# Feed-forward part in the attention block, with its weight splits moved and b2 added by VectorE

## The diff under test

The feed-forward block is taken apart into five functions, one for each engine, which are called at the end of each engine's program in the heads' block. TensorE waits for VectorE's last output operation, and for each token group for its merged tiles; SyncE starts its loads after the last context rows are ready. The memory of the feed-forward part is laid out first and freed, and the heads' memory takes the same place. The splits of the down and up weights move into head 7's output stage, after its step 5 of 0 to 15. GpSimd adds the up bias of the first two groups right after merging, makes the mask, and adds the up bias of the other two after the last low part of z. The additions of `b2` move from GpSimd to VectorE. The bodies not shown are as before.

```diff
@@ heads' block, end of each engine's program
                     sp.dma_start(ln_g[:, b], L1_cond_ln_g[one[b], :].broadcast_to([P, D])).then_inc(lng_in, 16)
+                feed_forward_sp(sp, one)
...
                     merge_outputs(b)
+                feed_forward_pool(pool)
...
                 for i in range(1, 2 * NT):
                     output(i)
+                feed_forward_pe(pe)
...
                 for i in range(1, 2 * NT):        # ScalarE
                     output(i)
+                    if i == 5:
+                        act.wait_ge(down_in, 16 * B)
+                        nc.scalar.activation(down_hi[:], down_raw, ACT.Copy).then_inc(wsplit_hi, 1)
+                        act.wait_ge(up_in, 16 * B)
+                        nc.scalar.activation(up_hi[:], up_raw, ACT.Copy).then_inc(wsplit_hi, 1)
+                feed_forward_act(act)
...
                 for i in range(1, 2 * NT):        # VectorE
                     output(i)
+                    if i == 5:
+                        dve.wait_ge(wsplit_hi, 1)
+                        nc.vector.tensor_tensor(down_lo[:], down_raw, f32(down_hi[:]), ALU.subtract).then_inc(
+                            wsplit_lo, 1)
+                        dve.wait_ge(wsplit_hi, 2)
+                        nc.vector.tensor_tensor(up_lo[:], up_raw, f32(up_hi[:]), ALU.subtract).then_inc(wsplit_lo, 1)
+                feed_forward_dve(dve)
@@ SyncE, feed-forward part
-        with nc.Block() as block:
-            @block.sync
-            def _(sp):
-                one = [bass.ds(sp.value_load(ids[0:1, 1, b:b + 1], min_val=0, max_val=NPROF - 1), 1) for b in range(B)]
+        def feed_forward_sp(sp, one):
+            sp.wait_ge(ctx_done, GB * B)
@@ GpSimd, feed-forward part
-                nc.gpsimd.memset(mask[:], 0.0).then_inc(mask_one, 1)
-                pool.wait_ge(mask_one, 1)
-                nc.gpsimd.affine_select(out=mask[:], ...).then_inc(mask_done, 1)
-                pool.wait_ge(upb_in, 16 * B)
-                for g in range(NG):
-                    rows = slice(g * GT, (g + 1) * GT)
-                    nc.gpsimd.tensor_tensor(normed[:, rows, :], acc[:, rows, :], up_b..., ALU.add).then_inc(accup_done, 1)
-                pool.wait_ge(lnb_in, 16 * B)
-                add_b(0)
-                pool.wait_ge(ffnb_in, 16 * 3)
-                pool.wait_ge(x_ready, XU)
-                pool.wait_ge(accup_done, NG)
-                for g in range(NG):
-                    rows = slice(g * GT, (g + 1) * GT)
-                    nc.gpsimd.tensor_tensor(acc[:, rows, :], acc[:, rows, :],
-                                            b2_row[:, :].unsqueeze(1).to_broadcast([P, GT, D]),
-                                            ALU.add).then_inc(resid_done, 1)
-                add_b(1)
+            pool.wait_ge(out_merged, NT)
+            pool.wait_ge(upb_in, 16 * B)
+            for g in range(GB):
+                add_up_bias(g)
+            nc.gpsimd.memset(mask[:], 0.0).then_inc(mask_one, 1)
+            pool.wait_ge(mask_one, 1)
+            nc.gpsimd.affine_select(out=mask[:], ...).then_inc(mask_done, 1)
+            pool.wait_ge(z_lo_done, NG)
+            for g in range(GB, NG):
+                add_up_bias(g)
+            pool.wait_ge(lnb_in, 16 * B)
+            for b in range(B):
+                add_b(b)
@@ TensorE, feed-forward part
             def inputs(g):
+                pe.wait_ge(out_merged, (g + 1) * GT)
                 for c in range(DC):
                     transposes("x", g, c, [acc[:, g * GT + n, c * P:(c + 1) * P] for n in range(GT)], x_ready)
...
+            pe.wait_ge(out_done, 2 * NT)
             for kind, i in order:
                 work[kind](i)
@@ ScalarE, feed-forward part
             tokens("x", 1, x_ready, x_hi)
-            act.wait_ge(down_in, 16 * B)
-            nc.scalar.activation(down_hi[:], down_raw, ACT.Copy).then_inc(wsplit_hi, 1)
             tokens("x", 2, x_ready, x_hi)
             tokens("x", 3, x_ready, x_hi)
-            act.wait_ge(up_in, 16 * B)
-            nc.scalar.activation(up_hi[:], up_raw, ACT.Copy).then_inc(wsplit_hi, 1)
@@ VectorE, feed-forward part
+            def residual(g):
+                rows = slice(g * GT, (g + 1) * GT)
+                dve.wait_ge(x_ready, XU)
+                dve.wait_ge(accup_done, NG)
+                nc.vector.tensor_tensor(acc[:, rows, :], acc[:, rows, :],
+                                        b2_row[:, :].unsqueeze(1).to_broadcast([P, GT, D]),
+                                        ALU.add).then_inc(resid_done, 1)
...
             tokens("x", 1, x_hi, x_lo)
-            split_down()
             tokens("x", 2, x_hi, x_lo)
             tokens("x", 3, x_hi, x_lo)
-            split_up()
...
             hidden(0)
             tokens("n", 1, n_hi, n_lo)
             statistics(2)
             statistics(3)
+            residual(0)
+            residual(1)
             normalise(2)
             normalise(3)
             block_diagonal(1)
             output(0)
             hidden(1)
+            residual(2)
+            residual(3)
             tokens("n", 2, n_hi, n_lo)
             tokens("n", 3, n_hi, n_lo)
```

More of the change, by code:

```diff
@@ L103, in build @@
         lng_in = sem("lng_in")
+        tail = ExitStack()
+        LORA = HID // D
+        WU = DC * HID // BANK
+        KD = BANK // D
+        UPT = BANK // D
+        UB = TB // UPT
+        XU = NG * DC
+        W1U = DC * HID // BANK
+        WTU = W1U + HT * D // BANK
+        down_hi = sb(tail, "down_hi", [P, B, DC, P], F32R)
+        down_lo = sb(tail, "down_lo", [P, B, DC, P], F32R)
+        up_hi = sb(tail, "up_hi", [P, B, D], F32R)
+        up_lo = sb(tail, "up_lo", [P, B, D], F32R)
@@ new lines, in build @@
+        down_b = sb(tail, "down_b", [P, B])
+        ln_b = sb(tail, "ln_b", [P, B, D])
+        w1T = sb(tail, "w1T", [P, DC, HID])
+        w2T = sb(tail, "w2T", [P, HT, D])
+        b1 = sb(tail, "b1", [P, HT])
+        b2_row = sb(tail, "b2_row", [P, D])
+        mod_scale = sb(tail, "mod_scale", [P, 1])
+        tokT_hi = sb(tail, "tokT_hi", [P, DC, T], F32R)
+        tokT_lo = sb(tail, "tokT_lo", [P, DC, T], F32R)
+        normed = sb(tail, "normed", [P, NT, D])
+        stats = sb(tail, "stats", [P, NT, 6])
@@ new lines, in build @@
+        w1e_lo = sb(tail, "w1e_lo", [P, DC, HID], F32R)
+        w2e_hi = sb(tail, "w2e_hi", [P, HT, D], F32R)
+        w2e_lo = sb(tail, "w2e_lo", [P, HT, D], F32R)
+        w2_raw = sb(tail, "w2_raw", [P, DC, HID])
+        w_sum = sb(tail, "w_sum", [P, WU, BANK])
+        w1_raw = flat3(w_sum).rearrange("p (t d) -> p t d", d=D)
+        GR = 2
+        g32 = sb(tail, "g32", [P, GR, BANK])
+        g_hi = sb(tail, "g_hi", [P, HT, BANK], F32R)
+        g_lo = sb(tail, "g_lo", [P, HT, BANK], F32R)
@@ new lines, in build @@
+        z, z_hi, z_lo = flat3(w1T).rearrange("p (g n) -> p g n", g=NG), g_hi, g_lo
+        assert DC * HID == NG * BANK and NG <= HT
+        ff_banks = [ps(tail, f"bank{i}", [P, BANK]) for i in range(8)]
+        tail.close()
+        downb_in = sem("downb_in")
+        lnb_in = sem("lnb_in")
+        w1_in = sem("w1_in")
+        w2_in = sem("w2_in")
+        ffnb_in = sem("ffnb_in")
+        tok_in = sem("tok_in")
+        stored = sem("stored")
+        wsplit_hi = sem("wsplit_hi")
+        wsplit_lo = sem("wsplit_lo")
@@ new lines, in build @@
+        x_ready = sem("x_ready")
+        x_hi = sem("x_hi")
+        x_lo = sem("x_lo")
+        z_ready = sem("z_ready")
+        z_f32 = sem("z_f32")
+        z_hi_done = sem("z_hi_done")
+        z_lo_done = sem("z_lo_done")
+        accup_done = sem("accup_done")
+        resid_done = sem("resid_done")
+        up_ready = sem("up_ready")
+        up_added = sem("up_added")
+        stat_done = sem("stat_done")
+        var_done = sem("var_done")
+        rstd_done = sem("rstd_done")
+        std_done = sem("std_done")
@@ new lines, in build @@
+        unit_done = sem("unit_done")
+        scaled_done = sem("scaled_done")
+        normed_done = sem("normed_done")
+        wt_ready = sem("wt_ready")
+        wt_done = sem("wt_done")
+        n_ready = sem("n_ready")
+        n_hi = sem("n_hi")
+        n_lo = sem("n_lo")
+        mask_one = sem("mask_one")
+        mask_done = sem("mask_done")
+        bd_done = sem("bd_done")
+        m_ready = sem("m_ready")
+        m_sum = sem("m_sum")
+        m_hi = sem("m_hi")
+        m_lo = sem("m_lo")
@@ new lines, in build @@
+        f1_ready = sem("f1_ready")
+        gelu_done = sem("gelu_done")
+        ghi_done = sem("ghi_done")
+        glo_done = sem("glo_done")
+        f2_ready = sem("f2_ready")
+        f2_done = sem("f2_done")
+        order = [("x", g) for g in range(NG)] + [("z", g) for g in range(NG)]
+        order += [("up", b) for b in range(B)] + [("wt", 0), ("n", 0), ("m1", 0), ("m2", 0), ("f1", 0), ("n", 1)]
+        order += [("f2", 0), ("f1", 1), ("n", 2), ("n", 3), ("m1", 1), ("f2", 1), ("m2", 1)]
@@ new lines, in build, with ff_bank @@
```

(236 more changed lines are left out.)

589 lines of the change are left out of this document (146 added, 443 removed).

## The computation

```python
x = x + _L0_ffn_ref(_L0_cond_ref(x, ...), ...)         # x: (2, 1024, 256); all attention heads
# _L1_cond_ref, weights picked by profile_ids
z = relu(einsum('bsh,bhk->bsk', hidden, Wd) + bd)      # Wd 256x128: "down"
y = hidden + einsum('bsk,bkh->bsh', z, Wu) + bu        # Wu 128x256: "up"
y = (y - mean(y)) * rsqrt(var(y) + 1e-5) * g + b
# _L1_ffn_ref
m1 = (even[:, :4, :, None] * odd[:, :4, None, :]).reshape(B, 1024, 256)
m2 = (even[:, 4:, :, None] * odd[:, 4:, None, :]).reshape(B, 256, 1024)
h = gelu(y @ W1.T + scale * einsum('bsd,bhd->bsh', y, m1) + b1)
out = h @ W2.T + scale * einsum('bsh,boh->bso', h, m2) + b2
x = x + out
```

## Where the time went without the edit

| | before |
|---|---|
| time, median of 3 runs | 1372.02 us (1371.82 to 1374.9) |
| profiled execution, its own time | 1371.85 us |
| its span | 1369.8 us |
| PE busy | 1304.5 us (95%) |
| DVE busy | 982.2 us (72%) |
| ACT busy | 677.8 us (49%) |
| POOL busy | 762.8 us (56%) |
| mean granted TensorE clock | 0.976 |

### Its profile

The page is one execution under the profiler, slowest core; times in us unless marked ns, Lnnn a source line. Parts: engine busy times, 40 slices in busy tenths (PEclk is TensorE's granted clock), DMA queues, the critical chain, the costliest instruction groups (busy, mean ns, idle before and its releaser), DMA issues. The chain is left out here.

```text
span 1369.8 us, 19948 instructions
## 1 busy us (share of the span) xinstructions
PE 1304.5 (95%) x6922; PEld 1087.1 (79%) x6922; DVE 982.2 (72%) x2044; ACT 677.8 (49%) x1358; POOL 762.8 (56%) x647
## 2 busy tenths in 40 slices
PE   8898999999999999999999999999999897969898
PEld 7676788888888888888888888888888776757798
DVE  5899867676767676767676767676868575769852
ACT  4352636363636363636464646463636353445542
POOL 3115642326574767476747674767476888844200
PEclk9999999999999999999999999999999999977889
DMA  6800212316362745274627462745264945020000
GB/s 184 240 4 1 70 54 72 106 37 180 77 157 47 190 88 159 42 196 86 162 39 197 88 158 40 199 87 161 40 188 89 263 65 93 1 74 1 17 17 31
DMA packets 166230, 136.87 MB, mean 100 GB/s; under 512 B 12629, under 2 KB 161397, under 8 KB 166133
## 3 DMA queue, kind: packets, MB, share of 16 engines
q1 hardware_dynamic: 126708, 91.54, 21.7%
q0 software_dynamic: 39424, 44.07, 18.3%
HBM read 74.72 MB, written 60.82 MB: 99 GB/s over the span
## 5 line engine op out<-in xcount | busy, mean ns | idle before, releaser
L874 POOL DMA_INDIRECT acc<-out_sorted,slot x224 | 346.8, 1548 | 66.7 <-issue 64.4
L1566 DVE SCALAR_TENSOR_TENSOR part_v<-pair,gates_v,part_v 128x128 f32<-128x128 f32 x768 | 216.7, 343 | 121.1 <-ACT part_v L1254 120.9
L860 POOL DMA_INDIRECT ctx_sorted<-rows,slot x224 | 217.8, 972 | 95.6 <-issue 68.1
L1254 ACT ACTIVATE part_v<-pair,gates_v 128x128 f32<-128x128 f32 x256 | 81.7, 364 | 273.1 <-PE pair L1020 273.1
L1592 DVE TENSOR_TENSOR attnT_lo<-turn,attnT_hi 128x512 fp32r<-128x512 f32 x256 | 174.1, 687 | 58.0 <-ACT attnT_hi L1278 57.7
L1278 ACT ACTIVATE attnT_hi<-turn 128x512 fp32r<-128x512 f32 x256 | 151.3, 598 | 80.6 <-PE turn L1078 78.4
L1078 PEld LDWEIGHTS turn<-ident,attn 128*128 128x128 f32 x1024 | 124.3, 141 | 49.8 <-DVE attnT_lo L1592 22.5
L1020 PE MATMUL pair<-wv_hi,yT_hi 128*128 128x512 f32 x512 | 162.6, 399 | 0.1
L1078 PE MATMUL turn<-ident,attn 128*128 128x128 f32 x1024 | 152.4, 274 | 8.9 <-DVE attnT_lo L1592 8.1
L1020 PE MATMUL pair<-wv_hi,yT_lo 128*128 128x512 f32 x512 | 160.8, 395 | 0.0
L1020 PE MATMUL pair<-wv_lo,yT_hi 128*128 128x512 f32 x512 | 160.7, 395 | 0.0
(11 more groups left out here) (328 smaller groups left out, 2952.3 us busy)
## 6 DMA issues: line engine op xcount, KB each, us to landing
out_sorted<-attn SPq DMA_DIRECT2D x70, 512.0 KB, 5.0
sorted_ctx<-ctx_sorted SPq DMA_DIRECT2D x70, 256.0 KB, 4.2
raw<-in_L_ffn_v_w_dram SPq DMA_DIRECT2D x16, 512.0 KB, 5.4
raw<-in_L_ffn_o_w_dram SPq DMA_DIRECT2D x8, 1024.0 KB
ctx_sorted<-zeros SPq DMA_DIRECT2D x2, 2560.0 KB, 15.6
ctx_sorted<-rows,slot POOLq DMA_INDIRECT x224
acc<-out_sorted,slot POOLq DMA_INDIRECT x224, 3.8
acc<-in_x_dram SPq DMA_DIRECT2D x4, 512.0 KB, 5.0
```

Of the source, the lines that this page charges most:

```text
L860: nc.gpsimd.indirect_dma_start(out=ctx_sorted[h % 2], out_offset=bass.IndirectOffsetOnAxis(ap=slot[:, s, h, b * TB + t:b * TB + t + 1], ax ...
L874: nc.gpsimd.indirect_dma_start(out=acc[:, n, :], out_offset=None, in_=out_sorted[h % 2], in_offset=bass.IndirectOffsetOnAxis(ap=slot[:, s, ...
L1254: nc.scalar.activation(part_v[:, n % RING, e, :], value_banks(t)[:, e * P:(e + 1) * P], ACT.Copy, scale=gates_v[:, n, h, e:e + 1]).then_in ...
L1566: ins = nc.vector.scalar_tensor_tensor(out=part_v[:, n % RING, j, :], in0=value_banks(t)[:, e * P:(e + 1) * P], scalar=gates_v[:, n, h, e: ...
```

## On the chip

Run time went down by 1.2%.

| | before | after |
|---|---|---|
| time, median (lowest to highest) | 1372.67 us (1371.8 to 1374.9) | 1356.68 us (1353.46 to 1359.55) |
| ratio to before, 95% interval | | 0.988 (0.9861 to 0.99) |
| profiled execution, its own time | 1371.85 us | 1358.63 us |
| its span | 1369.8 us | 1356.9 us |
| PE, DVE, ACT, POOL busy, us | 1304.5, 982.2, 677.8, 762.8 | 1302.9, 975.2, 677.3, 752.6 |

What follows compares the result with a forecast made beforehand. No single engine was taken to bound the kernel: the feed-forward start waits for the block boundary, TensorE for VectorE, VectorE for GpSimd. Terms -6 - 5 - 2.5 = -13.5 us gave 1358.5 us, range 1350 to 1365.

Steps and rivals of the forecast that it cites:

- The boundary, forecast 6 us: Between VectorE's last output operation and TensorE's first transpose: semaphores take away about 6 us, all on the path.
- left at 0: Up-bias additions beside the second batch's first statistics, and whether TensorE holds its high clock: left at 0.
- The splits, forecast 5 us: Before the down projection: down_lo takes 7.00 us beside GpSimd's additions where 0.69 would do; net about -5 us.
- The 1 us charged for the output stage: Head 7's output stage: the moved splits find shorter GpSimd operations and some VectorE slack per tile; cost 1 us.
- b2, forecast 2.5 us: First hidden group: g_lo subtractions gain about 5.7 us, VectorE pays +2.6 and +0.6 for four additions; net about -2.5 us.
- the estimate of 2.6: Two b2 additions in VectorE's full stretch before the second batch's normalisation, 1.3 us each: +2.6 us.
- The way to the other side: Output stage: GpSimd's merging holds both splits some 7 us each, TensorE stalls, about 1374 us; chance of slower 0.02.

## Review

### Why the prediction was right, and where a step of it was not

The forecast was 1358.5 us, from 1350 to 1365, and the time is 1356.68 us. The sum was 6 us for the block boundary, 5 us for the splits and 2.5 us for b2, added up. Its total of 13.5 us stands beside 16.0 measured. That it came so close is in part luck: the boundary term was too small, the splits and b2 terms were too large for what these two are worth within the whole change, and GpSimd's new order of additions, with which down_lo stays short even where the splits are not moved, was given no gain.

**The main cause.** Two waits stood in series ahead of the down projection, the first matmuls of the feed-forward part. The first was the block boundary: TensorE did nothing for 6.36 us after VectorE's last output operation, and then transposed on a clock of 0.61. Behind it came a VectorE subtraction, down_lo (the low part of the down weights), held for 7.00 us by GpSimd's additions of the up bias. The change removes both: the down projection starts 3.52 us behind VectorE's last output operation instead of 18.34, which is 14.8 of the 16.0 us. The boundary removed alone gave 4.8 us, the splits moved alone 5.2 us, and the whole change 16.0. With the boundary put back into the changed kernel it took 1365.46 us, 8.8 us more.

**The boundary, forecast 6 us.** The mechanism held and the wait was sized rightly (6.45 us between the changed kernel and that with the boundary put back). What the forecast left at 0 was the clock: behind the idle time the granted clock was 0.61, and the 32 transposes took 6.10 us, and 3.71 without it. With that the boundary is worth 8.8 us within the whole change, and only 4.8 alone, where the early start was lost in a longer wait for down_lo.

**The splits, forecast 5 us.** That GpSimd's additions hold down_lo was right: in the kernel before, with only a wait that makes GpSimd start after it, down_lo took 0.68 us instead of 7.00. The Trainium skill, "SBUF — State Buffer", section "Who interferes with whom", says that a VectorE instruction with two SBUF inputs contends with a GpSimd instruction that reads SBUF, and that one with at most one SBUF input does not, outside the two-port modes. The trace agrees: eight subtractions with one input in PSUM and one in SBUF ran in 4.88 us, 0.61 each, across GpSimd's additions, and down_lo has both inputs in SBUF. Alone the move gave 5.2 us, as forecast. But the step that took the terms as independent failed: with all else of the change in place, putting the splits back cost nothing (1356.29 us), since down_lo, now beside only two GpSimd additions, was through in 1.64 us. So the wait for down_lo can be taken away in two ways, by moving the splits or by GpSimd's new order together with the removed boundary, and the change holds both. And without the rest of the change, removing the boundary brought down_lo under GpSimd's whole run of one mask operation and four additions, 10.61 us. Which part of GpSimd's new order makes the difference, that two additions run instead of four or that they begin earlier, was not separated; nor was the boundary removed together with the splits moved and nothing else. The 1 us charged for the output stage did not show: the two subtractions fell into a pause of some 10 us in which ScalarE and VectorE wait for GpSimd, not into the slack between tiles.

**b2, forecast 2.5 us.** The step that failed is its size: with the additions of b2, the last bias, given back to GpSimd the kernel took 1357.75 us, 1.1 us more and with overlapping ranges. The low parts of the first hidden group did speed up, from one every 2.8 us to one every 1.15, and VectorE's first two additions cost 2.36 us, close to the estimate of 2.6. What was missed is TensorE: it ran out of work earlier, waited 5.14 us for VectorE to free its banks, was then granted 0.50 of its clock, and took 8.22 us for 24 matmuls that take 5.79 with b2 on GpSimd, and 4.93 for the next 8 instead of 3.62. In the profiled executions the low clock takes back 3.7 of the 4.3 us by which TensorE was ahead there.

**The way to the other side** (splits held in the output stage, 1374 us) did not occur: GpSimd was issuing gathers there, and down_lo took 0.68 us.

### What to carry to other kernels

Two waits in series can't be priced one by one: ask of each what the work behind it runs into once it comes earlier. Here either one alone gave about a third of what the whole change gave, so judge such a change with both removed. A VectorE operation with both inputs in SBUF should not be issued beside a run of GpSimd operations that read SBUF, if TensorE waits for it; give the run to a time when VectorE reads PSUM, or place the subtraction in a pause that is already there. Time won by VectorE ahead of a TensorE stage is only worth what TensorE does not lose by idling and then running at a lower clock: here a lead of 4.3 us shrank to 0.6. The same holds the other way round, and a long wait that is removed gives back more than its own length (8.8 us for a boundary wait of 6.45).

### What the runs showed of the hardware that was not expected

How long VectorE is held differs for the same pair of operations. down_lo waited out all that GpSimd had queued twice, 7.00 us in the kernel before and 10.61 us, over five GpSimd operations, with only the boundary removed. In other places it got in earlier: with the splits put back into the otherwise changed kernel it took 1.64 us, and the low parts of the first hidden group came through at one per GpSimd addition, every 2.8 us, where GpSimd adds b2. The Trainium skill, "SBUF — State Buffer", section "Summary: rules for kernel authors", has the second to issue blocked until the first has finished. Here it was sometimes that and sometimes several instructions more, so the measurement decides; what determines which of the two happens stays open.

A tiny operation can be held as well: VectorE's addition of epsilon on 128x4 elements takes 0.17 us in the kernel before, and 1.88 us at the same place in the changed kernel, where GpSimd's second pair of up-bias additions runs beside it and ends with it:

```profile
1213.81 1.88 DVE L532 TENSOR_SCALAR var_eps<-mean_var 128x4 f32<-128x4 f32 x1
```

```profile
1210.94 4.72 POOL L263 TENSOR_TENSOR normed<-acc,raw 128x1024 f32<-128x1024 f32 x2 [1.96 <-DVE g_lo L510]
```

That is 1.7 us that the change itself brings into the chain of waits, in return for holding those additions back. That GpSimd is the cause is read from the overlap and was not tested by itself.
